# Splitting the first batch's x inside the weight phase, and rotating the first keys on VectorE

### Which function is being tuned?

```python
q, k, v = split(x @ c_attn_w.T + c_attn_b)            # per head, 16 wide
q_lat, k_lat, v_lat = q @ q2l_w.T + q2l_b, k @ kv2l_w.T + kv2l_b, v @ kv2l_w.T + kv2l_b   # 32 wide
q_lat, k_lat = (t * cos + rotate_half(t) * sin for t in (q_lat, k_lat))
att = softmax(causal((q_lat @ wqk_w.T + wqk_b) @ k_lat.T * 32 ** -0.5))
x = layernorm(x + ((att @ v_lat) @ l2o_w.T + l2o_b) @ cproj_w.T + cproj_b)
x = layernorm(moe(x) + x)     # inside: out = ln(top2 experts + x)
```

### What does the change do?

The weight phase loads the first batch's x after the thirteen weight loads and splits it after the weights; TensorE waits for the thirteen weight loads alone, and the tables are waited for at the end of the phase. The latent products are split one by one as they are done. The high parts are stored from SyncE's queue, the low parts from ScalarE's. In the attention phase the items X of batch 0 are gone, and the rotation of the first unit's keys is done by VectorE at the place of the list where GpSimd did it. The x buffers are allocated beside the weights.

```diff
+        x_raw = [xs["raw"], sb("x_raw1", [P, T])]
         loads = [(wn, "w_nat"), (bd_lat, "bd_lat"), ...
-                 (wqk_raw, "wqk_bd"), (qb_raw, "wqk_b"), (wts["cproj"], "cproj"), (cproj_b, "cproj_b"),
-                 (wts["gate"], "gate"), (consts["cos"], "cos"), (consts["sin"], "sin"),
-                 (consts["ident"], "ident"), (consts["mask"], "mask")]
+                 (wqk_raw, "wqk_bd"), (qb_raw, "wqk_b"), (wts["cproj"], "cproj"), (cproj_b, "cproj_b")]
+        tables = [(wts["gate"], "gate"), (consts["cos"], "cos"), (consts["sin"], "sin"),
+                  (consts["ident"], "ident"), (consts["mask"], "mask")]
 @block.sync
+            for kc in range(KC):
+                sp.dma_start(x_raw[kc][:], dram["xT"][0, P * kc:P * kc + P, :]).then_inc(x_loaded, 16)
+            for dst, name in tables:
+                sp.dma_start(dst[:], dram[name]).then_inc(tables_loaded, 16)
...
-            sp.wait_ge(split, 1)
+            sp.wait_ge(lat_split, 2 * KC)
             for g in range(GROUPS):
-                for i, src in enumerate((lat_hi, lat_lo)):
-                    sp.dma_start(lat_dram[g, :, :, :, i, :], ...
+                sp.dma_start(lat_dram[g, :, :, :, 0, :],
+                             lat_hi[:, :, :, P * g:P * g + P].bitcast(F32)).then_inc(lat_kept, 16)
+        @block.scalar
+            act.wait_ge(lat_split, 4 * KC)
+            for g in range(GROUPS):
+                act.dma_start(lat_dram[g, :, :, :, 1, :],
+                              lat_lo[:, :, :, P * g:P * g + P].bitcast(F32)).then_inc(lat_kept, 16)
 @block.vector
-            dve.wait_ge(folded, 1)
+            for kc in range(KC):
+                for side in range(2):
+                    i = 2 * kc + side
+                    dve.wait_ge(products_done, i + 2)
+                    nc.vector.tensor_copy(lat_hi[:, kc, side, :], lat_ps[i][:]).then_inc(lat_split, 1)
+            for kc in range(KC):
+                for side in range(2):
+                    i = 2 * kc + side
+                    dve.wait_ge(lat_split, i + 1)
+                    nc.vector.tensor_tensor(lat_lo[:, kc, side, :], lat_ps[i][:], lat_hi[:, kc, side, :].bitcast(F32),
+                                            ALU.subtract).then_inc(lat_split, 1)
+            dve.wait_ge(products_done, 2 * KC + 2)
             nc.vector.tensor_scalar(vo_b[:]...
...
+            dve.wait_ge(x_loaded, 16 * KC)
+            for kc in range(KC):
+                nc.vector.tensor_copy(xs["hi"][:, kc, :], x_raw[kc][:]).then_inc(x_split, 1)
+            for kc in range(KC):
+                dve.wait_ge(x_split, kc + 1)
+                nc.vector.tensor_tensor(xs["lo"][:, kc, :], x_raw[kc][:], xs["hi"][:, kc, :].bitcast(F32),
+                                        ALU.subtract).then_inc(x_split, 1)
 attention phase, unit_items
+            if g == 0 and b:
+                put("X", *[("X", b, kc) for kc in range(KC)])
             if g == 0:
-                put("X", *[("X", b, kc) for kc in range(KC)])
 vector_items
+                elif kind == "ROPE" and n == 0 and it[2] == 1:
+                    rope_step(dve, nc.vector, n, *it[2:])
 gpsimd_items
-                    s, part, op = it[2:]
...
+                    if n or it[2] == 0:
+                        rope_step(pool, nc.gpsimd, n, *it[2:])
```

More of the change, by code:

```diff
@@ L36, with weight_phase @@
 VW = HD + 1
-def weight_phase(nc, dram, wts, consts, lat_dram, token_of_row):
+def weight_phase(nc, dram, wts, consts, lat_dram, token_of_row, xs):
     with ExitStack() as ctx:
@@ L63, in weight_phase @@
         b_ps = ctx.enter_context(nc.psum_tensor("b_ps", [P, HALF], F32))
-        loaded, m_done, m_copied = sem("w_loaded"), sem("m_done"), sem("m_copied")
-        folded, hi_ready, split = sem("folded"), sem("w_hi_ready"), sem("w_split")
-        vo_b_ready, zb_done, lat_kept = sem("vo_b_ready"), sem("zb_done"), sem("lat_kept")
+        x_raw = [xs["raw"], sb("x_raw1", [P, T])]
+        x_loaded, x_split, tables_loaded = sem("x0_loaded"), sem("x0_split"), sem("tables_loaded")
+        loaded, products_done, m_copied = sem("w_loaded"), sem("products_done"), sem("m_copied")
+        lat_split, vo_hi_ready, split = sem("lat_split"), sem("vo_hi_ready"), sem("w_split")
+        vo_b_ready, lat_kept = sem("vo_b_ready"), sem("lat_kept")
         no_token = sb("no_token", [P, ROWS // P, 2], I32)
-        zero_set, zeroed = sem("zero_set"), sem("zeroed")
+        zero_set = sem("zero_set")
         block = ctx.enter_context(nc.Block())
@@ L79, in _ @@
                 sp.dma_start(dst[:], dram[name]).then_inc(loaded, 16)
+            for kc in range(KC):
+                sp.dma_start(x_raw[kc][:], dram["xT"][0, P * kc:P * kc + P, :]).then_inc(x_loaded, 16)
+            for dst, name in tables:
+                sp.dma_start(dst[:], dram[name]).then_inc(tables_loaded, 16)
             sp.wait_ge(zero_set, 2)
-            sp.dma_start(token_of_row.rearrange("(p s) o -> p s o", p=P), no_token[:]).then_inc(zeroed, 16)
-            sp.wait_ge(split, 1)
+            sp.dma_start(token_of_row.rearrange("(p s) o -> p s o", p=P), no_token[:]).then_inc(tables_loaded, 16)
+            sp.wait_ge(lat_split, 2 * KC)
             for g in range(GROUPS):
-                for i, src in enumerate((lat_hi, lat_lo)):
-                    sp.dma_start(lat_dram[g, :, :, :, i, :],
-                                 src[:, :, :, P * g:P * g + P].bitcast(F32)).then_inc(lat_kept, 16)
+                sp.dma_start(lat_dram[g, :, :, :, 0, :],
+                             lat_hi[:, :, :, P * g:P * g + P].bitcast(F32)).then_inc(lat_kept, 16)
             sp.wait_ge(lat_kept, 16 * 2 * GROUPS)
-            sp.wait_ge(zeroed, 16)
+            sp.wait_ge(tables_loaded, 16 * len(tables) + 16)
+        @block.scalar
+        def _(act):
+            act.wait_ge(lat_split, 4 * KC)
+            for g in range(GROUPS):
+                act.dma_start(lat_dram[g, :, :, :, 1, :],
+                              lat_lo[:, :, :, P * g:P * g + P].bitcast(F32)).then_inc(lat_kept, 16)
+            act.wait_ge(lat_kept, 16 * 2 * GROUPS)
         @block.tensor
@@ L94, in _ @@
                 last = nc.tensor.matmul(m_ps[:, 0:P], kv_bd[:, i, :], lo_bd[:, i, :], start=i == 0, stop=i == 1)
-            last.then_inc(m_done, 1)
+            last.then_inc(products_done, 1)
             for kc in range(KC):
@@ L98, in _ @@
                     for i in range(2):
-                        nc.tensor.matmul(lat_ps[2 * kc + side][:, 2 * P * i:2 * P * i + 2 * P],
-                                         wn[:, 2 * side + i, P * kc:P * kc + P], bd_lat[:, side, :],
-                                         start=True, stop=True)
+                        last = nc.tensor.matmul(lat_ps[2 * kc + side][:, 2 * P * i:2 * P * i + 2 * P],
+                                                wn[:, 2 * side + i, P * kc:P * kc + P], bd_lat[:, side, :],
+                                                start=True, stop=True)
+                    last.then_inc(products_done, 1)
             for side in range(2):
@@ L116, in _ @@
                 last = nc.tensor.matmul(b_ps[:, cols], lo_bd[:, 1, :], kvb_rep[:, 1, :], start=False, stop=True)
-            last.then_inc(folded, 1)
+            last.then_inc(products_done, 1)
             pe.wait_ge(vo_b_ready, 1)
@@ L120, in _ @@
                 last = nc.tensor.matmul(m_ps[:, 0:C], vo_b[:, i, :], wts["cproj"][:, i, :], start=i == 0, stop=i == 1)
-            last.then_inc(zb_done, 1)
+            last.then_inc(products_done, 1)
         @block.vector
@@ L126, in _ @@
             nc.vector.memset(no_token[:, :, 1], 2 * B * T).then_inc(zero_set, 1)
-            dve.wait_ge(m_done, 1)
+            dve.wait_ge(products_done, 1)
             nc.vector.tensor_copy(vo_m[:], m_ps[:, 0:P]).then_inc(m_copied, 1)
@@ L134, in _ @@
             for kc in range(KC):
[L135 to L138, removed]
+                nc.vector.tensor_copy(wts["vo_hi"][:, kc, :], vo_ps[kc][:, 0:C]).then_inc(vo_hi_ready, 1)
+            dve.wait_ge(vo_hi_ready, KC)
             for kc in range(KC):
-                for side in range(2):
-                    nc.vector.tensor_tensor(lat_lo[:, kc, side, :], lat_ps[2 * kc + side][:],
-                                            lat_hi[:, kc, side, :].bitcast(F32), ALU.subtract)
                 nc.vector.tensor_tensor(wts["vo_lo"][:, kc, :], vo_ps[kc][:, 0:C],
                                         wts["vo_hi"][:, kc, :].bitcast(F32), ALU.subtract)
+            dve.wait_ge(x_loaded, 16 * KC)
[5 more added lines that the diff above has]
+                                        ALU.subtract).then_inc(x_split, 1)
             for side in range(2):
@@ L147, in _ @@
                                         lat_b[:, side:side + 1], None, ALU.add)
-            dve.wait_ge(zb_done, 1)
+            dve.wait_ge(products_done, 2 * KC + 3)
             nc.vector.tensor_tensor(wts["z_bias"][:], m_ps[:, 0:C], cproj_b[:], ALU.add).then_inc(split, 1)
```

(48 more changed lines are left out.)

### What did one profiled run look like?

One profiled execution on the slowest core, in us unless ns is written; L12 is line 12 of the kernel. 1 busy time (PEld: TensorE's weight loads), 2 busy tenths in 40 slices (PEclk: granted clock), 3 DMA queues, 4 the chain that ended last, 5 costly groups with the idle time before them and its releaser, 6 DMA issues. The chain is left out here.

```text
span 2406.7 us, 43666 instructions
## 1 busy us (share of the span) xinstructions
PE 2111.4 (88%) x12268; PEld 1473.2 (61%) x12268; DVE 1718.2 (71%) x4997; ACT 1365.9 (57%) x3316; POOL 1302.6 (54%) x1478
## 2 busy tenths in 40 slices
PE   2698899899899899899989989974399999999598
PEld 2455555555556566556555555633299988988487
DVE  3477577678668668768767768825588888888398
ACT  0255555565555565565565556563278777778254
POOL 1545544774665556566475476451677777776000
PEclk7789898999899899999999989995699999999799
DMA  4555655565555645755654656515022222222475
GB/s 125 124 126 136 123 108 141 125 140 127 129 114 117 152 107 116 161 118 116 150 124 110 149 122 136 114 41 201 21 77 74 72 72 74 76 72 65 160 244 170
DMA packets 190519, 284.47 MB, mean 118 GB/s; under 512 B 54072, under 2 KB 111056, under 8 KB 190160
## 3 DMA queue, kind: packets, MB, share of 16 engines
q1 hardware_dynamic: 170832, 237.48, 41.6%
q0 software_dynamic: 17152, 35.81, 4.9%
q10 hardware_dynamic: 2304, 8.39, 0.9%
HBM read 99.48 MB, written 37.90 MB: 57 GB/s over the span
## 5 line engine op out<-in xcount | busy, mean ns | idle before, releaser
L516 ACT ACTIVATE probs<-scores_T 128x512 f32<-128x512 f32 (+3 forms) x1536 | 654.6, 492 | 249.2 <-PE scores_T L406 237.7
L749 POOL TENSOR_SCALAR_AFFINE_SELECT probs<-probs 128x256 f32<-128x256 f32 x512 | 206.1, 411 | 529.1 <-ACT probs L516 526.1
L464 PE MATMUL ring<-k_stack,q_stack_b 96*128 96x512 f32 (+3 forms) x1024 | 398.7, 432 | 21.4 <-DVE neg_part L661 9.5
L661 DVE TENSOR_REDUCE neg_part<-ring 128x1 f32<-128x512 f32 x512 | 333.5, 684 | 97.9 <-PE ring L464 94.8
L406 PE MATMUL scores_T<-q_stack_b,k_stack 98*128 98x512 f32 (+3 forms) x1024 | 321.0, 389 | 46.0 <-ACT probs L516 44.5
L423 PE MATMUL o_ps<-probs,v_ones 128*17 128x512 f32 (+3 forms) x3072 | 344.3, 522 | 1.8 <-POOL probs L749 1.6
L464 PEld LDWEIGHTS ring<-k_stack,q_stack_b 96*128 96x128 f32 x1024 | 194.3, 199 | 228.3 <-issue 80.1
L666 DVE CUSTOM_DVE_ANT_0 ring<-ring,mask 128x384 f32<-128x384 f32 (+3 forms) x512 | 243.6, 507 | 118.8 <-PE ring L464 116.7
L666 DVE CUSTOM_DVE_ANT_0 ring<-ring,mask,neg_part 128x384 f32<-128x384 f32 (+3 forms) x512 | 260.5, 554 | 69.6 <-PE ring L464 68.7
L1063 ACT ACTIVATE o_sb<-ht_ps,ln_b,ln_g 128x128 f32<-128x128 f32 x544 | 217.8, 450 | 93.7 <-PE ht_ps L1012 86.0
L406 PEld LDWEIGHTS scores_T<-q_stack_b,k_stack 98*128 98x128 f32 x1024 | 188.5, 201 | 101.0 <-ACT probs L516 78.9
(11 more groups left out here) (186 smaller groups left out, 4554.8 us busy)
## 6 DMA issues: line engine op xcount, KB each, us to landing
u_rot<-u SPq DMA_DIRECT2D x128, 256.0 KB, 3.7
k_stack<-u_rot SPq DMA_DIRECT2D x128, 256.0 KB
lat_w<-lat_split SPq DMA_DIRECT2D x32, 512.0 KB
q_stack_a<-u_rot SPq DMA_DIRECT2D x64, 256.0 KB
q_stack_b<-u_rot SPq DMA_DIRECT2D x64, 256.0 KB
k_stack<-u SPq DMA_DIRECT2D x64, 256.0 KB
y<-y_rows SPq DMA_DIRECT2D x32, 512.0 KB, 6.3
x_raw<-in_xT SPq DMA_DIRECT2D x16, 512.0 KB, 4.7
```

The costliest lines, as they stand in the source:

```text
L464: nc.tensor.matmul(out[:, 0:k1 - k0], q_stack[qb // 4][0:3 * L, row_buf(n, qb // 4), h, P * (qb % 4):P * (qb % 4) + P], k_stack[0:3 * L, n ...
L516: nc.scalar.activation(probs[:, s % 2, h, cols], sc[(t + j) % 3][:, HALF - w:HALF], ACT.Exp).then_inc(exp_done, 1)
L661: nc.vector.tensor_reduce(neg_part[:, n % 2, part_col], src[:], AX_X, ALU.max, negate=True).then_inc(max_taken, 1)
L749: nc.gpsimd.affine_select(both, both, [[0, 2], [1, P]], ALU.is_ge, zero, base=0, channel_multiplier=-1).then_inc(kept, 1)
```

### How fast was the old version?

| what | us |
|---|---|
| median time of three runs | 2425.51 |
| profiled execution, its own time | 2408.44 |
| its span, first to last instruction | 2406.7 |
| TensorE matmul busy | 2111.4 (88%) |
| VectorE, ScalarE, GpSimd busy | 1718.2 (71%), 1365.9 (57%), 1302.6 (54%) |
| mean granted TensorE clock | 0.925 |
| cproj_b, the 13th load: issued, then to landing | 6.46, 2.8 |
| x_raw, 512 KB: issue to landing, median | 3.5 |
| mask, the last load: issued, then to landing | 8.83, 6.2 |
| first score product (S) starts | 89.07 |

### What did the forecast say?

TensorE was taken to bound the kernel from the first attention scores on, after a serial head. The first U product, 24.5 us earlier, less 0 to 1.5 for the keys' rotation, gave 2425.5 less 24, 2401.5 us, range 2393 to 2411.

### Did it help?

The edit saved 1.1% of the run time.

The kernel after took 2399.55 us (median of six runs, 2383.96 to 2408.02) beside 2424.02 us for the kernel before (six runs, 2411.52 to 2430.32). The ratio is 0.9894 with a 95% interval of 0.9855 to 0.9933: about 24.5 us faster. Ratios leave out single times more than 1.5% above the fastest of a kernel, so a ratio can differ a little from that of two medians.

A forecast was written before the change was run, and what follows sets the result against it.

The forecast's parts named there:

- TensorE starts when thirteen loads have landed, five microseconds earlier: Head's start: TensorE waits for thirteen loads, not cos, sin and mask; products begin near 10 us, five earlier than 15.11.
- The weight phase ends near 28.5 us: End of the weight phase: vo_b at about 21 us, VectorE's work after it ending near 28, the phase near 28.5.
- Two queues: Weight phase: the stores of the four lat_hi and lat_lo pairs, on two queues, should land near 27 us.
- x out of the serial stretch, 3.5 to 4 us left for lat_w: Start of attention phase: only lat_w (512 KB) stands before the first U product, near 32.5 us against 57.17.
- The keys' rotation gives nothing, or loses up to 1.5 us: First unit's keys: on VectorE behind the second QL, ending at 82.6 us against 82.75 on GpSimd; 0 to 1.5 lost.
- The other side: a lower granted clock over the longer rest eats the gain: Stretch after the head: mean clock 0.914 in place of 0.925 would eat 25 us, ending about 2427; same 0.08, slower 0.03.
- The sum: Whole head: first U product near 32.5 us against 57.17 gives 24.5, less 0 to 1.5 lost; 2425.5 less 24 is 2401.5.
- the head's time comes off the end whole: Head before the first attention scores: a serial stretch, so what it loses should come off the end nearly whole.

### Why was the prediction right?

**The main cause is the serial head: the first attention score product starts 27.8 us earlier (89.10 to 61.29 us), and the work behind it takes as long as before.** The time fell by 24.5 us, from 2424.02 to 2399.55 (ratio 0.9894, interval 0.9855 to 0.9933); 2401.5 had been forecast. In the two profiled executions the part behind the first score product took 2317.6 and 2320.9 us. In single runs that part also varies with the granted TensorE clock, by as much as the gain; at equal clock it is the same before and after (below).

The head's 27.8 us are made of these stretches, read from the two timelines:

| stretch (a U product is a matmul of x that forms the latent queries and keys) | before, us | after, us | gain, us |
|---|---|---|---|
| start to first weight product | 15.11 | 9.65 | 5.5 |
| to the addition `vo_b` | 10.89 | 9.85 | 1.0 |
| to the end of the weight phase | 16.83 | 6.68 | 10.1 |
| to the first U product | 14.34 | 3.40 | 10.9 |
| to the first score product | 31.93 | 31.71 | 0.2 |

- *TensorE starts when thirteen loads have landed, five microseconds earlier.* Right: 9.65 us against 15.11. The wait now ends on the thirteenth load.
- *The weight phase ends near 28.5 us.* Right in kind, 2.3 us too late: it ended at 26.18. The forecast left the chain from the first product to `vo_b` at 10.9 us; it took 9.85, since the sixteen latent products took 4.77 us where they had taken 5.81, and the products began at 9.65, not 10. The other 0.9 us lies mostly in VectorE's work behind `vo_b`, put at 7 us and measured at 6.0 (19.50 to 25.49). The shorter latent products are not the change's doing: with the whole change in place and a long wait ahead of it the same sixteen took 5.88 us, so 1.0 of the head's 27.8 us is a difference between executions. With the split made to wait for all products, the scores started 6.1 us later, 1.2 of it from later products; so the split beside the products is worth about 5 of the 10.1 us of that stretch. The rest of it is left by subtraction: stores were released part by part and no longer after VectorE's last operation. No run isolated that.
- *Two queues.* The forecast had the stores of both queues land near 27 us, without pricing the second queue by itself. It is worth nothing here: with all eight stores on one queue the scores started at 61.32 us against 61.29. The Trainium skill says the same in "DMA: Bandwidth & Descriptors", section "Issuing engines are not separate DMA queues": DMAs of several engines end on the same sixteen DMA engines, and a second issuer saves only the time of issuing. Here the trace agrees: the last issue ended at 22.8 us with two queues and 23.1 with one. What the run leaves open is a kernel in which the stores end last by far: here VectorE's last operation, at 25.5 us, lets the phase end little sooner than the 26.18 measured, so stores that landed sooner would have gained almost nothing.
- *x out of the serial stretch, 3.5 to 4 us left for lat_w.* Right: 3.40 us are left of 14.34. (TensorE's idle time of 29.50 us, which the forecast lays wholly on x, began at 27.67, inside the weight phase; x's own part was the 14.34.) With x put back into the attention phase the first U product started at 40.19 us instead of 29.58 and the scores at 71.89: x is worth 10.6 us, and its split costs the weight phase 0.4.
- *The keys' rotation gives nothing, or loses up to 1.5 us.* Right: with it back on GpSimd the scores started at 61.06 us, 0.2 earlier. Six operations of 0.68 us in place of six of 1.25 do not help, because on VectorE they stand behind the queries' second subtraction (QL), which ends at 50.9 us, and because the keys' low part then waits for all six. The first keys are stacked (stored for the score products) from 55.30 us instead of 53.60, and yet the scores start together. That the queries' stores, issued until about 52.7 us, are what hides the difference fits the traces but was not tried: from 49.5 to 59.5 us the DMA engines are busy throughout either way, at 223 and 221 GB/s, and the keys' high part lands 4.1 us after its issue with the rotation on VectorE and 5.5 us with it on GpSimd. The Trainium skill ("GPSIMD Engine Reference", section "Elementwise — side-by-side cycle accounting") gives GpSimd 1.96 times VectorE's time for such an addition of 2048 elements; the rows here show 1.84 at 512.
- *The other side: a lower granted clock over the longer rest eats the gain.* It did not. By an estimate from the single times (less 1.7 us between time and span, less the first score product's start) the part behind the head took 2333 us in the median of the six runs before and 2337 in that of the six after.
- *The sum.* The forecast counted 24.5 us at the first U product, where 27.6 were gained; at the end 24.5 were measured. The term of the phase's end was too small by 2.3 us and that of lat_w by 0.6; that the total still fell on the number is luck, since six times of one kernel spread by 19 us before and 24 after.

**What was assumed and does not hold as a rule: that the head's time comes off the end whole.** With the whole change kept and a pure wait of 27.9 us ahead of it, which puts the first score product back to 89.20 us, five runs spread from 2393 to 2432 us, and their ratio to the kernel before, 0.9887, is as low as that of the change. With a wait that moved the first score product by 114.4 us, the time rose by 92.4 (2491.93 us). The times alone therefore do not show that the gain is the head's. What was given back went with the granted clock. The part behind the first score product ("rest") can be estimated for every run from its span, and the clock of the rest from the run's mean clock, less the head's share (0.71 in the head before, 0.75 after, 0.82 and 0.91 with the two waits, each from one profile). The share has to be taken out, since the profile reads 1.00 as long as TensorE has not begun, 122 us in the longest head. Rests in us, by this estimate, in some bands of the clock:

| clock of the rest | before | after | wait 27.9 us | wait 114.4 us |
|---|---|---|---|---|
| 0.918 to 0.920 | 2333.9 | 2337.6 | 2337.8 | none |
| 0.922 to 0.923 | 2333.8 to 2341.6 (eight runs) | 2335.5, 2340.4 | none | 2331.3 |
| 0.928 to 0.934 | 2317.6, 2318.7 | 2326.9 | 2322.2 | 2311.1 to 2315.3 (four runs) |
| 0.936 to 0.938 | none | none | 2302.4, 2306.4 | none |

Over the 35 runs of these four kernels that list a clock (without the longest of the five), one straight line of rest against clock fits all: the rests run from 2302 to 2345 us, and the mean distance from the line is 0.7 us before, 0.4 after, -0.7 and -2.2 with the waits. So at equal clock the rest is the same in all four to about 3 us. The head's 27.8 us come off whole there within those 3 us, and no other part of the change, such as the new place of the buffers, need be called on. The interval of the measured gain (16 to 35 us) is as wide as it is because the clock moves the rest from run to run. Why the clock was higher behind the longer waits stays open; no run here varied what the engines do during the wait.

### What carries over to other kernels?

Read the head of a kernel as a chain of its own: where nothing overlaps, every wait that ends on something that isn't needed yet (tables in the same semaphore as weights, a load that a phase boundary holds back, stores behind the last operation) is time, and the fix is to load and split the next phase's input while the present one stores. Before an operation is moved to a faster engine or a transfer to a second queue, look at what stands before it in the new engine's order and at what ends the wait behind it: both moves here changed nothing. When one kernel's runs spread by 1%, show a head's gain in the timeline, where it is steady to about 1 us here, compare the rest at equal granted clock, and use the times only to see that the gain arrives.

### What did the runs show of the hardware?

The mean granted clock of the same program on one core differs from run to run, and the time with it: six runs of the kernel after have 0.924, 0.922, 0.918, 0.918, 0.915 and 0.911 and spans of 2388.2, 2382.2, 2396.8, 2401.7, 2398.9 and 2406.3 us. That spread is as large as the change's gain. By the estimate above, 0.01 of clock is worth about 18 us of this kernel's rest.

The sixteen latent products of the weight phase took 5.81 us before and 4.77 after the change, and again 5.80 and 5.88 in two runs that keep the products as in the kernel after. In each, TensorE starts three of them in every 0.8 us at first and five or more later; the rate rose about 4 us after the first of the sixteen in the kernel before and about 2.5 us after it in the kernel after. The granted clock of that stretch reads 1.00 in all four profiles and does not show this.

VectorE's first copy of x took 2.42 us where the next took 0.69; both before the change and with x put back, it ended about 0.5 us after GpSimd's memset of k_stack, beside which it had started. Two copies in the weight phase, where GpSimd is idle, took 1.28 us together. The two lines of the kernel before:

```profile
42.98 6.92 POOL L797 MEMSET k_stack<- 2x8192 f32 x1
...
48.02 2.42 DVE L636 CAST x_hi<-x_raw 128x1024 fp32r<-128x1024 f32 x1
```

The Trainium skill states in "Advanced Engine Details and Errata", section "VectorE Performance Modes", that VectorE's second port is shared with GpSimd, and that GpSimd's instructions and those of VectorE that use both ports block each other. These rows agree if the copy is one of those, which no run here shows.
